# A two-layer decoder with a routed expert layer: context keys and values computed once, and 52 expert tiles planned before the last batch is through

## The chip, the cores and the metric

One core of one Trainium2 chip. The time is the device time of the whole kernel in microseconds (us). The program runs on one core, so there are no other cores to compare with.

## The reference, cut to what matters

The input x is [16, 256, 256] (batches, tokens, features), the context is [16, 77, 256]. Six sub-layers follow each other, each as x = x + f(layernorm(x)):

```python
x = x + windowed_attention(norm(x), L0_attn_W*)             # 16 heads of 16, a window of 9 tokens
x = x + cross_attention(norm(x), ctx, L0_xattn_*)            # keys and values: ctx @ Wk + bk, ctx @ Wv + bv
x = x + ternary_linear(norm(x), packed_weight)               # int8-like activations, ternary weights
x = x + causal_linear_attention(norm(x), L1_attn_W*)         # rope, elu + 1, running sums
x = x + cross_attention(norm(x), ctx, L1_xattn_*)            # the same context, other weights
# the expert layer:
probs = softmax(h @ router_w.T); weights, indices = top_k(probs, 2); weights /= weights.sum + 1e-6
h13 = h @ w13[e]; gate, up = split(h13); y = (silu(gate) * up) @ w2[e]     # e in 8, 256 -> 1024 -> 512 -> 256
x = x + sum over the two chosen experts of weight * y
```

Everything is float32 but the ternary layer. Each of the 4096 tokens goes to two of the eight experts, so there are 8192 rows of expert work.

## The kernel before, in words

**Layers (build_layers).** The 16 batches go through four stages, each with buffers, semaphores and two PSUM banks of its own: A (windowed attention), C0 (first cross attention and the ternary layer), L (linear attention) and C1 (second cross attention and the routing). In pass `it` stage A works on batch it, C0 on it-1, L on it-2, C1 on it-3 (`LAG`), so that passes -1 to 18 exist; passes 4 to 14 are one hardware loop. Each stage is a Python generator that yields after each piece. For each engine a string (`ORDER`) says in which order the pieces of the stages are put into its queue: a, b, c, d are A, C0, L, C1; capitals are the heads of the next batch (its layer norm and first projections). Engines run their queues strictly in that order, and wait by semaphore.

**Context.** In the head of each C0 and C1 batch TensorE computes keys (L715) and values (L719, L725) of that batch's context, ScalarE evicts them (L495, L501), GpSimd spreads the keys over head blocks (`kbd`, L378), VectorE writes `vtail` (L1029); SyncE loads the context itself ahead (L262, L265).

**Routing.** The tail of C1 (`route`, L1206 to L1246) finds for each token two experts and the rows it gets in `sorted_rows` in DRAM, a region of 4224 rows for each expert; `next_row` holds the next free row of each. Four indirect DMAs of GpSimd (L405) write the rows of a batch.

**Experts (build_experts).** A second block with its own buffers. The first block ends in a barrier of all engines. Then VectorE makes a plan (L1467 to L1497): which expert and which 128 rows each of NJ = 72 tiles takes, from the counts of all 16 batches. GpSimd writes rows of padding (L1339, L1342) behind each expert's last row. SyncE loads the expert weights, two experts ahead. ScalarE loads a tile's 128 rows (L1417). For tile j TensorE's queue holds: transposes of the rows (`psH`, L1372), transposes of tile j-1's inner rows (`psT`, L1378), gate and up products (`gu`, L1387), the down product of tile j-1 (`psY`, L1398). The lines that set the order are:

```python
if tile_here:                  # step(j): rows of tile j
    landed(pe, h_in, j, q); ... pe.transpose(psH...)      # L1372
if tile_before: ... pe.transpose(psT, inner of j-1)        # L1378
if tile_here:
    pe.wait_ge(hT_sb, j + 1); ... pe.matmul(gu[:, q, g])   # L1387
if tile_before: ... pe.matmul(psY)                         # L1398
```

ScalarE copies the transposed rows (L1423) and inner rows (L1430), takes the tanh of the gate (L1433) and scales the result (L1438); VectorE multiplies (L1514, L1519); GpSimd adds the tile's rows to `sum_scratch` in DRAM by an indirect DMA (L1353), one at a time. At the end SyncE copies `sum_scratch` to the output (L1333).

Of the kernel before, what the change touches and what calls it, by code (L numbers as in the profile page):

```python
# [7 lines left out]
F32 = mybir.dt.float32  # L8
# [40 lines left out]
NJ = (2 * B * S) // P + E  # L49
# [68 lines left out]
_CROSS = {"ctx_in": 64, "kv_ps": 2, "ck": 1, "kbd": 2, "vmain": 1, "vtail": 1, "q_ps": 1, "qT": 1, "s_ps": NUNIT,  # L118
# [16 lines left out]
def mega_kernel(nc, a, out):  # L135
    ctx = ExitStack()
    with ctx:
        sb = lambda name, shape, dt=F32: ctx.enter_context(nc.sbuf_tensor(name, shape, dt))
        acc_dram = nc.dram_tensor("sum_scratch", [B * S + P, D], F32).ap()
        v_dram = nc.dram_tensor("v_scratch", [SPAD, D], F32).ap()  # L140
        hs_dram = nc.dram_tensor("sorted_rows", [E * CAP + P, ROW], F32).ap()
# [3 lines left out]
        build_layers(nc, ctx, a, acc_dram, v_dram, hs_dram, tab, table, next_row)  # L145
        build_experts(nc, a, acc_dram, hs_dram, tab, table, next_row, out)

def build_layers(nc, held, a, acc_dram, v_dram, hs_dram, tab, table, next_row):

    with ExitStack() as ctx:
# [18 lines left out]
                  ("pT", [P, NU, WIN]), ("oT", [P, KD, S]), ("x_out", [P, TB, D]), ("small", [P, 160])),  # L170
            "C": (("h", [P, TB, D]), ("hT", [P, KD, S]), ("qT", [P, KD, S]), ("crep", [P, KD, P + TAIL]), ("ck", [P, KD, SC]),
# [8 lines left out]
        }  # L180
        for i, name in enumerate(STREAMS):
            t = {n: sb(f"{n}_{name}", shape) for n, shape in BUFFERS[name[0]]}
# [4 lines left out]
            T[name] = t  # L187
        tA, tC0, tL, tC1 = (T[n] for n in STREAMS)
        tC0["xa"] = sb("xa_C0", [P, TB, D])
        tC0["hq"] = sb("hq_C0", [P, TB, D], BF16)  # L190
        tC0["hTb"] = sb("hTb_C0", [P, KD, D], BF16)
# [4 lines left out]
        maski = tC0["qT"][:, 0, 0:TB * SC].rearrange("p (t s) -> p t s", t=TB).bitcast(I32)  # L196

# [5 lines left out]
        init_pe = sem("init_pe")  # L203
        N_CONST = 10
# [15 lines left out]
        def run(eng, engine, stages, it):  # L220

            programs = {}
            for name, turn in zip(STREAMS, "abcd"):
# [4 lines left out]
            for turn in ORDER[engine]:  # L228
                if turn in programs:
                    next(programs[turn])  # L230
            for program in programs.values():
                assert next(program, "end") == "end", (engine, it)

        def iterate(eng, engine, stages):

            for it in range(-1, max(LAG.values()) + 1):
                run(eng, engine, stages, it)
            with eng.Fori(max(LAG.values()) + 1, B - 1) as it:
                run(eng, engine, stages, it)
            for it in range(B - 1, B + max(LAG.values())):  # L240
                run(eng, engine, stages, it)
# [5 lines left out]
        def _(sp):  # L247
            sp.dma_start(tab[:, :], a["tables"]).then_inc(consts_in, 16)
            for q in range(4):
# [10 lines left out]
            def load_ctx(t, batch):  # L260
                for lo, n_c in ((0, SC), (SC, P - SC)):
                    sp.dma_start(t["crep"][:, :, lo:lo + n_c], a["ctxT"][bass.ds(batch, 1), :, :, 0:n_c]  # L262
                                 .rearrange("o p k s -> (o p) k s")).then_inc(t["sem"]["ctx_in"], 16)
                for k in range(KD):
                    sp.dma_start(t["crep"][:, k, P:P + TAIL].rearrange("p (r s) -> p r s", r=NP4),  # L265
                                 a["ctxT"][bass.ds(batch, 1), :, k, P - SC:SC].rearrange("o p s -> (o p) s").unsqueeze(1)
                                 .broadcast_to([P, NP4, REST])).then_inc(t["sem"]["ctx_in"], 16)
# [4 lines left out]
            for t in (tC0, tC1):  # L272
                load_ctx(t, 0)
# [1311 lines left out]
```

## Time and profile before

| what | us |
|---|---|
| median of 3 runs (lowest, highest) | 1956.32 (1948.24, 1966.58) |
| the profiled execution, device time | 1956.34 |
| its span, first to last instruction | 1954.5 |
| TensorE busy, share of the span | 1669.5, 85% |
| VectorE, ScalarE, GpSimd busy | 1029.7, 790.9, 588.4 |
| granted TensorE clock, mean | 0.918 |

### The profile page before, as it was taken

Reading aid. Unit: us, or ns where it says so; the run is one execution under the profiler, and the core shown is the slowest. Engines: PE = TensorE matmul, PEld = TensorE weight load, DVE = VectorE, ACT = ScalarE, POOL = GpSimd, SP = SyncE. Lnnn points to the kernel's source line nnn. Section 1 sums busy time; section 2 is a strip of 40 time slices with the busy share of each in tenths; the row PEclk is TensorE's granted clock in tenths of the full one; section 3 lists DMA queues with packets and bytes.
Section 4 is the critical chain, followed back from the end, with each engine's and each line's share of the span. In section 5 each row is a group of like instructions: output and inputs, shape, how many; then the busy total and the mean of one; then the engine's idle time right before and its main releaser. Section 6 shows DMA issues by size and latency. Waiting matters only on the chain. (4 is left out here: it accounts for less than half of the span.)

```text
span 1954.5 us, 32647 instructions
## 1 busy us (share of the span) xinstructions
PE 1669.5 (85%) x10232; PEld 1276.8 (65%) x10233; DVE 1029.7 (53%) x2922; ACT 790.9 (40%) x1890; POOL 588.4 (30%) x908
## 2 busy tenths in 40 slices
PE   2679989999999999999999999877519999999995
PEld 2567778787787787777877877655305555555553
DVE  2256668667676675676766866653222323232321
ACT  1324635636446356364463563431102232323231
POOL 2121342432423414424234244132022222222221
PEclk9778999989999898998998999877559999999997
DMA  4010111111111111111111111000063222222224
GB/s 132 18 18 14 29 33 20 36 34 18 26 29 28 31 18 36 35 18 26 29 28 31 18 35 27 7 16 17 6 264 76 41 41 41 41 41 40 41 40 105
DMA packets 187408, 77.27 MB, mean 40 GB/s; under 512 B 151025, under 2 KB 181953, under 8 KB 185569
## 3 DMA queue, kind: packets, MB, share of 16 engines
q1 hardware_dynamic: 163120, 47.91, 10.7%
q0 software_dynamic: 13872, 19.16, 5.8%
q10 hardware_dynamic: 10368, 9.59, 1.9%
q8 instruction: 27, 0.44, 0.1%
q14 instruction: 21, 0.16, 0.0%
HBM read 49.06 MB, written 31.75 MB: 41 GB/s over the span
## 5 line engine op out<-in xcount | busy, mean ns | idle before, releaser
L1387 PE MATMUL gu<-w,hT 128*128 x576 | 268.0, 609 | 31.8 <-ACT hT L1423 31.5
L1387 PEld LDWEIGHTS gu<-w,hT 128*128 128x128 f32 x576 | 104.4, 191 | 153.0 <-issue 153.0
L1514 DVE SCALAR_TENSOR_TENSOR gated<-th,gu 128x512 f32<-128x512 f32 x72 | 49.5, 687 | 281.6 <-ACT th L1433 281.6
L395 POOL TENSOR_TENSOR s_C<-s_C,small_C 128x616 f32<-128x616 f32 x64 | 77.9, 1217 | 393.8 <-DVE small_C L1055 393.8
L760 PE MATMUL ps<-vmain_C,pT_C 128*128 128x34 f32 x1024 | 136.7, 280 | 14.9 <-ACT pT_C L533 13.1
L760 PEld LDWEIGHTS ps<-vmain_C,pT_C 128*128 128x128 f32 x1024 | 132.2, 201 | 23.9 <-ACT pT_C L533 23.1
L1398 PEld LDWEIGHTS psY<-w,innerT 128*128 128x128 f32 x576 | 109.6, 190 | 45.9 <-issue 34.9
L1398 PE MATMUL psY<-w,innerT 128*128 x576 | 136.2, 380 | 0.8 <-ACT innerT L1430 0.8
L525 ACT ACTIVATE s_C<-s_C 128x512 f32<-128x512 f32 x128 | 82.1, 642 | 111.4 <-DVE s_C L1059 66.8
L1353 POOL DMA_INDIRECT sum_scratch<-y,to x72 | 112.1, 1558 | 34.4 <-issue 34.4
L1438 ACT ACTIVATE y<-psY,gate 128x256 f32<-128x256 f32 x72 | 34.1, 473 | 215.9 <-PE psY L1398 215.9
L1352 POOL TENSOR_TENSOR ticks<-tab 128x1 f32<-128x1 f32 x72 | 13.6, 189 | 330.2 <-ACT y L1438 327.8
L635 PE MATMUL ps<-hT_C,w 128*128 128x256 f32 x256 | 93.4, 528 | 21.9 <-ACT hT_C L446 21.9
L218 POOL TENSOR_TENSOR small_C<-tab 128x1 f32<-128x1 f32 x80 | 15.4, 193 | 313.9 <-DVE small_C L974 162.1
L745 PE MATMUL ps<-kbd_C,qT_C 64*128 64x308 f32 x512 | 97.9, 478 | 8.2 <-DVE o_C L1072 4.9
L690 PE MATMUL ps<-pT_A,vw_A 128*128 128x96 f32 (+2 forms) x704 | 90.8, 289 | 11.8 <-DVE pT_A L1015 11.8
L690 PEld LDWEIGHTS ps<-pT_A,vw_A 128*128 128x128 f32 x704 | 87.8, 205 | 15.0 <-issue 14.8
L532 ACT ACTIVATE pT_C<-ps 128x512 f32<-128x512 f32 x128 | 76.1, 594 | 53.1 <-PE ps L754 53.1
L635 PEld LDWEIGHTS ps<-hT_C,w 128*128 128x128 f32 x256 | 64.1, 263 | 43.5 <-ACT hT_C L446 32.1
L753 PE MATMUL ps<-tab,s_C 128*128 128x128 f32 x512 | 83.4, 290 | 9.8 <-DVE s_C L1063 5.1
L674 PE MATMUL ps<-kg_A,qbd_A 128*128 128x64 f32 x704 | 86.7, 276 | 0.2 <-ACT kg_A L466 0.2
L674 PEld LDWEIGHTS ps<-kg_A,qbd_A 128*128 128x128 f32 x704 | 82.2, 192 | 6.9 <-DVE s_A L1000 5.4
(257 smaller groups left out, 3794.7 us busy)
## 6 DMA issues: line engine op xcount, KB each, us to landing
hin<-sorted_rows ACTq DMA_DIRECT2D x72, 130.0 KB, 2.1
w<-in_w SPq DMA_DIRECT2D x8, 1024.0 KB, 7.1
vw_A<-v_scratch SPq DMA_DIRECT2D x256, 22.0 KB, 2.1
w<-in_proj SPq DMA_DIRECT2D x4, 1024.0 KB, 8.7
x_A<-in_x SPq DMA_DIRECT2D x16, 256.0 KB, 2.9
v_scratch<-v_A SPq DMA_DIRECT2D x16, 256.0 KB, 2.1
sum_scratch<-x_out_C SPq DMA_DIRECT2D x16, 256.0 KB, 2.2
w<-in_w SPq DMA_DIRECT2D x8, 512.0 KB, 8.2
```

The lines of the kernel that those rows point to most:

```text
L395: pool.tensor_tensor(t["s"][:, u % 2], t["s"][:, u % 2], mx.unsqueeze(2).broadcast_to([P, HH, SC]), ALU.subtract).then_inc(s["shift_p"], 1)
L525: act.activation(pairs[:, :, 0:P], pairs[:, :, 0:P], ACT.Exp, scale=DH ** -0.5)
L532: act.activation(t["pT"][:, 0:NP4 * P], t["ps"][:, 0, :], ACT.Copy)
L635: last = pe.matmul(t["ps"][:, bank, at:at + S], w[:, mat, k, half * P:(half + 1) * P], t["hT"][:, k, :], start=(k == 0), stop=(k == KD - 1))
L674: last = pe.matmul(t["ps"][:, b % 2, u % 8 * 2 * WIN:(u % 8 + 1) * 2 * WIN], t["qbd"][:, half, j].rearrange("p h q -> p (h q)"), t["kg"][: ...
L690: return pe.matmul(dst, t["vw"][:, j, half * P:(half + 1) * P], pT[:, j + 1 - n_j:j + 1, half, :, RADIUS:RADIUS + n_q], start=True, stop=True)
L745: last = pe.matmul(t["ps"][:, g, 0:HG * SC], t["qT"][rows, half, tile * P:(tile + 1) * P], t["kbd"][rows, half], start=True, stop=True)
L753: pe.transpose(t["ps"][:, 0, r * P:(r + 1) * P], flat[:, r, 0:P], ident)
L760: pe.matmul(o[:, r * 2 * DV:(r + 1) * 2 * DV], t["pT"][:, r * P:(r + 1) * P], t["vmain"][:, half * NP4 + r], start=(r == 0), stop=False, s ...
L1353: pool.indirect_dma_start(acc_dram[:, :], bass.IndirectOffsetOnAxis(ap=to[:, q:q + 1], axis=0), y[:, q], None, compute_op=ALU.add).then_in ...
L1387: last = pe.matmul(gu[:, q, g], hT[:, q, k], w13[:, bass.ds(e, 1), k, g * FF:(g + 1) * FF].rearrange("p o n -> p (o n)"), start=(k == 0), ...
L1398: last = pe.matmul(psY[:, r, 0:D], innerT[:, r, c], w2[:, bass.ds(e, 1), c, :].rearrange("p o n -> p (o n)"), start=(c == 0), stop=(c == N ...
```

## The change

- **Context once.** In passes -1 and 0 TensorE computes keys and values of all 16 contexts for both cross attentions: 28 steps (`KV_STEPS`, 16 of keys with 308 columns, 12 of values), interleaved with the first batch by strings of their own (`FILL`). ScalarE evicts each and stores it to DRAM. After that SyncE loads, for each batch and stage, `kbd`, `vmain` and `vtail` with 14 DMAs (before: 4 DMAs of context). Eight matmuls for each head, their evictions and the spreading are gone from the passes. `ORDER` is new for all engines.
- **No barrier, weights in freed buffers.** One block. Buffers are laid out so that experts 0 to 3 fit into stage A's, and 4 to 7 into A's `x_out` and L's. SyncE loads the first four ahead of pass 16 and the others at the start of pass 18, when L is through; the tile loop's own buffers lie over C0's.
- **A plan in two parts.** At the start of the last pass (18, where only C1 of batch 15 is left) VectorE plans N_SURE = 52 tiles out of the full blocks of 128 rows that 15 batches gave; the other N_LATE = 19 are planned when batch 15 is counted. NJ is 71, not 72. Padding is written by SyncE before batch 15's rows are.
- **Eight tiles in the last pass** (`N_DRAIN`): their pieces ("x" in the `DRAIN` strings) are interleaved with C1's pieces ("d") of batch 15, the late plan is "p". The rows of batch 15 are written only after the rows of tiles 6 and 7 have been loaded; the load of tile 8 waits for batch 15's rows.
- **Next tile's rows early.** For tile j TensorE's queue now holds gate and up of j, row transposes of j+1, down of j-1, inner transposes of j. Row and inner transposes share the bank `psT`.

```diff
-NJ = (2 * B * S) // P + E
+N_SURE = ((2 * (B - 1) * S - E * (P - 1)) // P) // 2 * 2
+NJ = (2 * B * S) // P + E - 1
+N_LATE = NJ - N_SURE
+N_DRAIN = 8
...
             programs = {}
+            if isinstance(it, int) and it in FILL:
+                programs["x"] = context
+            if isinstance(it, int) and it == LAST:
+                programs["x"], programs["p"] = tiles, late
...
+                for r in range(NP4):
+                    sp.dma_start(t["vtail"][r * REST:(r + 1) * REST, :, r, 0:DH],
+                                 halves[bass.ds(batch * SC + (P - SC), REST), :, r, 1]).then_inc(sems["v_in"], 16)
...
                     if head:
-                        if not isinstance(n, int) or n + 1 < B:
-                            after(sp, t, "kv_ps", n, 2)
-                            load_ctx(t, n + 1)
+                        if first(n):
+                            sp.wait_ge(all_out[i], 16 * KV_OUTS)
+                        after(sp, t, "o_ps", n, 0)
+                        load_ctx(t, i, n)
...
+                        if isinstance(n, int) and n == B - 1:
+                            pool.wait_ge(padded, 16 * (E + 1))
+                            for j in (N_EARLY - 2, N_EARLY - 1):
+                                landed(pool, h_in, j, j % 2)
...
-                        after(pe, t, "ctx_in", n, 64)
                         after(pe, t, ("x_out", "pos")[i], n, 0)
-                        for half in range(KD):
-                            for k in range(KD):
-                                pe.matmul(t["ps"][:, 1, half * SC:(half + 1) * SC], w[:, (X0K, X1K)[i], k, half * P:(half + 1) * P],
-                                          t["crep"][:, k, 0:SC], start=(k == 0), stop=(k == KD - 1))
...
+            def step(j, q):
+                for _ in gate_up(j, q):
+                    pass
+                rows_T(j + 1, 1 - q)
+                down(j - 1, 1 - q)
+                inner_T(j, q)
+
+            pe.wait_ge(plan_step, PLAN_SURE + PLAN_LATE)
+            with pe.Fori(0, (NJ - 1 - N_DRAIN) // 2) as i:
+                step(2 * i + N_DRAIN, 0)
+                step(2 * i + N_DRAIN + 1, 1)
...
+DRAIN = {
+    "SP": "d",
+    "Pool": "dddxdxxxdxxxx",
+    "ScalarE": "dddddxxdxdxdxxdxxxxdxxdxxdxxxxxxxxxxxxxxxxxxx",
+    "TensorE": "ddddddddxxdxdxdxxdxdxxdxxxxxdxxdxxxdxxxxxxxxxxxxxxxxxxxxx",
...
+FILL = {
+    -1: {"SP": "A", "Pool": "A", "ScalarE": "AAxxxxxxx", "TensorE": "Axxxxxxx", "VectorE": "AA"},
+    0: {"SP": "aaBA", "Pool": "aBA", "ScalarE": "axxxxaxxxxaxxxxxaxxxxaxxxxBBABA",
+        "TensorE": "axxaxxxaxxaxxaxxxaxxaxxaxxxaxxBBA", "VectorE": "aaaaaaaaaBBAA"},
+}
```

## Rows read from the trace of the kernel before

**Rows 1.** The page: the span in 40 equal slices, TensorE and its clock
```profile
PE   2679989999999999999999999877519999999995
PEclk9778999989999898998998999877559999999997
```
**Rows 2.** Busy time by window; start:end, length, engines (x instructions), clock, DMA share, GB/s
```profile
28.00:68.00 40.00, 24.73 (x127) 22.19 (x127) 8.95 (x10) 8.49 (x20) 2.56 (x1) 0.79 0.11 16
656.00:733.00 77.00, 72.08 (x543) 59.98 (x542) 54.83 (x155) 40.62 (x102) 27.73 (x46) 0.98 0.14 28
1205.00:1282.00 77.00, 64.52 (x425) 49.73 (x424) 44.71 (x140) 31.90 (x79) 25.20 (x43) 0.87 0.06 16
1386.00:1418.00 32.00, 15.73 (x56) 12.35 (x57) 8.31 (x39) 5.08 (x12) 1.50 (x5) 0.50 0.03 9
1421.00:1460.00 39.00, 1.00 (x3) 0.63 (x4) 9.39 (x30) 0.38 (x1) 12.81 (x13) 0.50 0.69 272
1525.00:1923.00 398.00, 370.86 (x1344) 224.58 (x1342) 116.41 (x366) 118.62 (x246) 106.49 (x122) 1.00 0.26 40
```
**Rows 3.** The tile x_out_L: stage L's residual, min/median/max ns, first and last start
```profile
L981 DVE TENSOR_TENSOR x_out_L<-ps,x_out_C x16: 691/692/692, 194.6 to 1351.3; 128x512 f32<-128x512 f32 x16
```
**Rows 4.** Timeline of a steady pass's head: start, length, instruction, idle before it
```profile
657.80 1.02 PE L715 MATMUL ps<-crep_C,w 128*128 128x77 f32 x8
...
659.98 1.89 PE L643 MATMUL ps<-w,oT_A 128*128 128x256 f32 x8
...
661.70 1.01 PE L715 MATMUL ps<-crep_C,w 128*128 128x77 f32 x8
...
666.12 0.66 PE L628 MATMUL ps<-tab,h_C 128*128 128x128 f32 x4 [2.07 <-ACT h_C L438]
```
**Rows 5.** Timeline of the fill: first transposes, and stage A's first residual
```profile
28.34 1.09 PE L628 MATMUL ps<-tab,h_A 128*128 128x128 f32 x4 [11.71 <-ACT h_A L438]
...
67.99 0.69 DVE L981 TENSOR_TENSOR x_out_A<-ps,x_A 128x512 f32<-128x512 f32 x1 [12.78 <-PE ps L643]
```
**Rows 6.** Timeline of the seam: last row numbers, first gate product
```profile
1420.53 0.17 DVE L1246 CAST posi_C<-small_C 128x2 int32<-128x2 f32 x1
...
1459.66 5.59 PE L1387 MATMUL gu<-w,hT 128*128 x8 [0.67 <-ACT hT L1423]
```
**Rows 7.** Timeline of the last pass: batch 15's fourth scores, and its ranks
```profile
1384.27 1.40 PE L745 MATMUL ps<-kbd_C,qT_C 64*128 64x308 f32 x4 [0.63 <-DVE o_C L1072]
...
1417.62 0.61 PE L822 MATMUL ps<-small_C,tab 128*128 128x16 f32 x2 [5.33 <-DVE h_C L1233]
```
**Rows 8.** The chain that ended last, in order of time: gate products of tiles 8 and 71
```profile
1512.52 3.70 PE gu L1387 x8
...
1923.34 3.70 PE gu L1387 x8
```
**Rows 9.** Timeline of one tile in the steady tile loop
```profile
1603.87 3.69 PE L1387 MATMUL gu<-w,hT 128*128 x8 [0.46 <-ACT hT L1423]
...
1607.40 1.89 PE L1398 MATMUL psY<-w,innerT 128*128 x8
...
1607.69 0.69 DVE L1519 SCALAR_TENSOR_TENSOR inner<-gated,gu 128x512 f32<-128x512 f32 x1 [0.49 <-PE gu L1387]
...
1609.13 0.38 PE L1372 MATMUL psH<-tab,hin 128*128 128x128 f32 x2
...
1609.87 0.38 ACT L1423 ACTIVATE hT<-psH 128x256 f32<-128x256 f32 x1
...
1610.39 3.70 PE L1387 MATMUL gu<-w,hT 128*128 x8 [0.44 <-ACT hT L1423]
```
**Rows 10.** Timeline of SyncE: issue of the 16 window loads of stage A
```profile
40.94 7.95 SPq L294 DMA_DIRECT2D vw_A<-v_scratch  x16
```
**Rows 11.** The page: DMA issues, KB each, median us from issue to landing
```profile
vw_A<-v_scratch SPq DMA_DIRECT2D x256, 22.0 KB, 2.1
sum_scratch<-y,to POOLq DMA_INDIRECT x72, 3.8
```

More of the change, by code:

```diff
@@ new lines, in inner_T, with down @@
+            def inner_T(j, q, rows_next=True):
+                pe.wait_ge(inner_sb, j + 1)
+                pe.wait_ge(hT_sb, j + 2 if rows_next else j + 1)
+                if not isinstance(j, int) or j >= 1:
+                    pe.wait_ge(innerT_sb, j)
+                for c in range(NC):
+                    last = pe.transpose(psT[:, c * P:(c + 1) * P], inner[:, q, c * P:(c + 1) * P], ident)
+                last.then_inc(innerT_ps, 1)
+            def down(j, q):
+                e = pe.value_load(plan[0:1, 0, bass.ds(j, 1)], min_val=0, max_val=E - 1)
+                pe.wait_ge(innerT_sb, j + 1)
+                if not isinstance(j, int) or j >= 1:
+                    pe.wait_ge(e_y_sb, j)
+                for c in range(NC):
+                    last = pe.matmul(psY[:, q], innerT[:, q, c], w2(e, c), start=(c == 0), stop=(c == NC - 1))
+                last.then_inc(e_y_ps, 1)
@@ new lines, in tiles, with none @@
+            def tiles():
+                pe.wait_ge(plan_step, PLAN_SURE)
+                rows_T(0, 0)
+                yield
+                for j in range(N_DRAIN):
+                    yield from gate_up(j, j % 2)
+                    rows_T(j + 1, 1 - j % 2)
+                    yield
+                    if j:
+                        down(j - 1, 1 - j % 2)
+                        yield
+                    inner_T(j, j % 2)
+                    yield
+            def none():
+                return
+                yield
@@ L914, in _ @@
+            for _ in gate_up(NJ - 1, 0):
+                pass
+            down(NJ - 2, 1)
+            inner_T(NJ - 1, 0, rows_next=False)
+            down(NJ - 1, 0)
         @block.vector
@@ L1491, in _ @@
[L1491 to L1498 removed]
+                yield
@@ new lines, in late, with step @@
+            def late():
+                yield from count_tiles(True)
+                yield from plan_link(dve.tensor_tensor(e8[:, 1], e8[:, 1], used, ALU.subtract))
+                yield from make_plan(N_SURE, N_LATE, False)
+                assert done[0] == PLAN_SURE + PLAN_LATE, done
+            iterate(dve, "VectorE", {"A": stage_A, "C0": stage_cross(tC0, 0), "L": stage_L, "C1": stage_cross(tC1, 1)}, context(),
+                    tiles(), late())
+            def step(j, q):
+                gate_rows(j, q)
+                inner_rows(j, q)
+                row_gate(j + 1, 1 - q)
+                targets(j, q)
```

730 lines of the change are left out of this document (427 added, 303 removed).

## The prediction

> **What bounds the kernel now.** I read the page's slices first [rows 1]: TensorE is at nine tenths or more from about 150 us to 1220, falls to half and less until 1460, and is full again to 1930. So there are three stages with different limits, and I cut windows to them [rows 2].
>
> In the steady passes TensorE shows 72.1 busy of 77.0 us at a clock of 0.98, while VectorE shows 54.8 and the others less. It has one pause worth the name, 2.07 us in front of the C1 head's transposes, which wait for ScalarE's normalised rows [rows 4]. Stage L's residual starts 16 times between 194.6 and 1351.3 [rows 3], so the 15 passes from pass 3 to 17 take 1156.7 us, 77.1 each. That is the largest piece. But TensorE's work is not all of it: pass 16, where stage A has gone, shows only 64.5 busy and still takes 77 us, because stage C1's own chain (scores, exponents, transposes, values four times over, then routing) has a length that does not shrink with its neighbours.
>
> The last pass has C1 of batch 15 alone: 15.7 busy of 32.0 at a clock of 0.50 [rows 2]. Then comes the seam: the last row numbers at 1420.53, the first gate product at 1459.66 [rows 6], 39 us in which TensorE shows 1.0 [rows 2]. After it the tile loop shows 370.9 of 398 with full clock [rows 2]; the chain that ended last runs through `gu` and `psY` there, with tiles 8 and 71 starting at 1512.52 and 1923.34 [rows 8], so 63 periods take 410.82, 6.52 each.
>
> **Context out of the passes.** From the first L715 at 657.80 to the next group at 659.98 are 2.18 us for one head's 20 recorded matmuls, and the second head shows the same group from 661.70 [rows 4]. Two heads: 4.4 us of a pass. The evictions, `vtail` and `kbd` also stood between the residual and the statistics of the head on VectorE and GpSimd, so part of the 2.07 us goes too, as the new strings put pieces of A and C0 in front of the C1 head; I take 0.8 of it. 5.2 us a pass, 15 passes: 78 us. The ends: if C1's chain sets the pass and only the shorter head helps, about 2.2 us a pass, 33 us; if all of the pause goes too and the stretches at half clock inside a pass get fewer (the 8s and 9s of the clock's slices, [rows 1]), about 7.5 us, 112 us. I take the middle-upper value since the row of the steady pass has TensorE at 0.94 busy with only small pauses.
>
> On how one counts: the matmuls L643 with 256 columns show 1.89 us busy and are followed 1.72 us after their start [rows 4], so I count by starts. The Trainium skill (Trainium Kernel Development and Optimization, Performance Expectations) says that matmul busy time is a bad metric as matmuls are pipelined; the trace agrees by 1.89 against 1.72. By busy time the context would be worth some 10% more.
>
> **What comes in for it: the fill.** 8 recorded matmuls of 256 columns take 1.72 us, 0.215 each [rows 4]. A key step has 4 of 308 columns, 0.26 each by proportion: 16 steps, 16.6 us. The value steps have together 20 blocks of 4 records: 17.2. So 34 us of TensorE at full clock. Stage A's first batch took from 28.34 to 67.99 [rows 5], with TensorE 24.7 busy of 40 at a clock of 0.79 [rows 2]. Stage A's own matmuls are about 20 us by starts at full clock; with 34 they are 54, and some 6 us of pauses and low clock: 60 in place of 39.7, so 20 later. The same fill loses the two or three heads of context of passes 1 and 2 (2.2 us each plus the wait they made) and is denser: 7 back. Net +13; ends +3 (idle TensorE takes more of it) and +30 (half clock for half of the stretch). The 28 stores issue from ScalarE, which shows 8.5 busy of 40 there: no cost. If that cover failed they would cost 0.5 us each, 14.
>
> **SyncE's queue.** It issued 16 + 1 + 1 + 1 + 8 DMAs a pass, now 16 + 1 + 1 + 1 + 28. 16 window loads take 7.95 us, 0.50 each [rows 10], and land in 2.1 [rows 11], the nearest rows to the new loads with their short pieces. 47 x 0.50 is 24 us of a pass of 72. What could wait: C0's loads stand behind the load of x for A, which waits for A's residual. The eight key loads then need 0.5 + 8 x 0.5 + 2.1 = 6.6 us; the way from A's residual through statistics, GpSimd, ScalarE and the projection to the first scores is longer: A's output product is through at 661.70, the C1 head's transposes come at 666.12 [rows 4] and C0's after them, then its projection, 1.7 us, and two evictions, 10 us as an estimate. I take nothing; at 1 us an issue it would be some 2 us a pass.
>
> **The last pass and the seam.** Before, from the last L residual (1351.3) to tile 8's gate product (1512.52) are 161.2 us [rows 3, 8]. Now eight tiles are done by then. Path after the change: to the end of the fourth scores 1384.27 + 1.4 [rows 7], 34.4 us after the residual, less 2.2 for the head's context: 32.2. From there to the ranks at 1417.62 were 32 us with TensorE half idle [rows 2, 7]. Into these the string puts 19 tile pieces: eight half gate products (each 1.77), three down products (1.73), five row and three inner transposes: 22.5 us at full clock. C1's own matmuls there are 15.7 busy at 0.50, so some 8 at full clock; 22.5 + 8 fits in 32, but pieces block each other by up to 1.8 us at nine places and the clock is not full at once: I take 40. After the ranks stand the inner transposes of tile 3 and tiles 4 to 7: 0.4 + 4 x 5.93 (below) = 24.1. In the same time batch 15's rows are written: the writes wait for tile 7's rows, the load of tile 8 waits for the writes, and ScalarE's evictions are queued behind that load. Tile 7's load comes some 5 us after the ranks (a gate product and the row transposes of tile 4 on), lands 2.1 later [rows 11], and four writes at twice the 3.8 of one scatter [rows 11] end at 14.7, where ScalarE would have come to tile 8's load at about 11. TensorE has a tile of work queued meanwhile, so I take 1.2 of the 3.7. Sum: 32.2 + 40 + 24.1 + 1.2 = 97.5 in place of 161.2: **-63.7**. Ends: 91 and 130. The plan (18 links on VectorE, which shows 8.3 busy of 32 there [rows 2]) and the second half of the weights and the padding (6.3 and 3.2 MB, 35 us at the 272 GB/s of the seam [rows 2]) lie beside C1's chain and are needed at its end. If that cover were gone, batch 15's writes, and tile 8 with them, would wait for the rest of the 35.
>
> **The tile loop.** In the tile of 1603.87 the gate products are followed by the down product 3.53 later, that by transposes at 1609.13, and then TensorE waits 0.44 for the rows' copy (ScalarE, 1609.87 to 1610.25) and starts the next at 1610.39 [rows 9]. Row transposes 0.22 and inner ones 0.44 end at 1609.79 by starts, so 0.60 us of each 6.52 is that wait. With the next tile's rows transposed a step early nothing is waited for there. What is late next: the inner rows, ready at 1607.69 + 0.69, 4.5 us after the tile's start, and their transposes now begin 5.48 after it (3.53 + 0.22 + 1.73): 1 us of slack. The bank shared by the two kinds of transposes is freed by one copy of ScalarE early in the step, before 3.53. The scatter's chain: 3.8 to land [rows 11] and some 0.9 to issue, under 5.93. ScalarE's load of rows waits for VectorE's gate, which now comes after the inner rows, at about 5.2; the down product's eviction at 5.8 stands behind it and nothing of TensorE hangs on it for 3.5 us. So 5.93. From tile 8 to the last tile: 62 x 5.93 = 367.7 in place of 410.8: **-43.1**, of which one tile fewer is 6.5. Ends: 62 x 5.83 and 62 x 6.52, so -49 to -6.5. After the last gate product nothing changes (31.2 us to the end of the span).
>
> **Sum.** -78 + 13 - 63.7 - 43.1 = -171.8, on the profiled execution's 1956.3, which is the median's too: **1785 us**.
>
> **Rivals.**
> (a) C1's own chain sets the pass. For: pass 16 at 77 us without stage A [rows 2]. Against: it ran there at a clock of 0.87, and alone, at about half clock, the chain took 69 us, from 1351.3 to 1420.53 [rows 3, 6]. Then 33 in place of 78: 1829. Chance 0.16.
> (b) The last pass stays at half clock. Tiles come between waits, and TensorE alternates. The row of the last pass has 0.50 with half the time busy; the tile loop has 1.00 [rows 2]. Then 19 pieces are 45 us and C1's 16, and of the tiles behind the ranks the first runs slowly: 32 + 65 + 30, 127 in place of 97.5: 1815. Chance 0.10. The Trainium skill (TensorE: Matmul & The Clock Gate, HAM oscillation) has a kernel whose matmul bursts are broken by waits drop back to half clock in each; it would speak for this rival.
> (c) The tile loop keeps its period, as another wait (ScalarE's load behind VectorE's gate, or the shared bank) takes the place of the old one: 62 x 6.52, +37: 1822. For: ScalarE now waits for two things in a row. Against: a slack of 1 us and more everywhere. Chance 0.12.
> (d) Slower than before: SyncE's small loads set the pass. Keys for C0 would come late by the whole difference, in each of 15 passes; slower than before from 171.8 / 15 = 11.5 us a pass on, so 83.4 us and more, which takes 1.8 us an issue (47 a pass) where the row has 0.50 [rows 10]. At 2 us each: 94 a pass, 2115. Chance 0.02.
> (e) More than forecast: the new strings take all pauses, 7.5 us a pass: 1751. Chance 0.12.
> Forecast itself, within 20 us of 1785: 0.48.
>
> **Range.** The unknown sizes (fill -10 to +17, passes, last pass -6 to +30) and the rivals (a), (b), (c), (e), two of them together being rare, give 1740 to 1845; outside of it are (d) and double misses. About 1% is what a measurement of this kernel can tell from no change. Faster by over 1%: 0.95; within: 0.02; slower: 0.03.
>
> **What would show it.** Stage L's residuals 72 us apart; stage A's first residual near 88 and the first L residual near 208; no stretch of idle TensorE after the last row numbers; tile 8's gate product 97 us after the last L residual, with the clock at 1.00 from tile 1 or 2 on; gate products 5.93 apart with no wait for `hT`. Wrong would be: passes still near 75 with longer pauses in front of C1's pieces; scores waiting on the key loads; GpSimd's scatter of tile 0, queued in front of C1's second norm, holding C1 back; ScalarE standing at tile 8's load for more than 5 us.

## The result: 4.2% faster, and 94 us short of the forecast

| | median us (lowest, highest) | ratio to before, 95% interval |
|---|---|---|
| before | 1961.45 (1948.24, 1970.45), 4 runs | |
| changed | 1879.39 (1877.09, 1880.68), 4 runs | 0.9584 (0.9547 to 0.9621) |
| forecast | 1785, range 1740 to 1845 | |

The direction was right, the size was not, and the range did not hold the time. The profiled execution of the changed kernel took 1880.68 us with a span of 1878.8, 75.7 less than the span of before (1954.5). I cut it at the marks of the forecast.

The page's slices, TensorE and its clock, changed kernel:
```profile
PE   3778898988989989889898898987869999999995
PEclk9878898999989999999899998988669999999998
```
Against [rows 1] the seam's hole is gone, but in the steady passes TensorE's busy row shows 8s where it showed only 9s. The same mark as [rows 3], stage L's residual (min/median/max ns, first and last start):
```profile
L1370 DVE TENSOR_TENSOR x_out_L<-ps,x_out_C x16: 691/692/692, 220.6 to 1375.1; 128x512 f32<-128x512 f32 x16
```
That is 1154.4 us for 15 passes, 77.0 each, where before had 1156.7. The other marks are tile 8's gate product at 1474.24 and the last one at 1847.75 (rows below).

| stretch | before | forecast | measured |
|---|---|---|---|
| start to first L residual | 194.6 | +13 | 220.6: +26.0 |
| 15 passes | 1156.7 | -78 | 1154.4: **-2.3** |
| last L residual to tile 8's gate product | 161.2 | -63.7 | 99.2: -62.0 |
| tile 8 to the last tile | 410.8 | -43.1 | 373.5: -37.3 |
| sum | | -171.8 | -75.6 |

So 76 of the 96 us that are missing were missing in the passes.

**The head of a steady pass.** Timeline of the changed kernel around the head of C1 (start, length, instruction, idle before it):
```profile
760.12 1.07 POOL L575 DMA_INDIRECT sorted_rows<-h_C,posi_C  x1 [0.17 <-issue]
...
760.76 0.69 DVE L1370 TENSOR_TENSOR x_out_L<-ps,x_out_C 128x512 f32<-128x512 f32 x1 [0.60 <-PE ps L936]
...
763.12 0.24 DVE L1363 BATCH_NORM_AGGREGATE small_C<-small_C 128x2 f32<-128x6 f32 x2
...
764.20 0.96 POOL L575 DMA_INDIRECT sorted_rows<-h_C,posi_C  x1 [0.31 <-issue]
...
765.18 0.32 POOL L319 TENSOR_TENSOR small_C<-tab 128x1 f32<-128x1 f32 x1
...
766.98 1.09 ACT L639 ACTIVATE h_C<-x_out_L,small_C 128x256 f32<-128x256 f32 x2 [7.11 <-POOL small_C L530]
...
768.22 1.09 PE L921 MATMUL ps<-tab,h_C 128*128 128x128 f32 x4 [4.41 <-ACT h_C L639]
...
769.99 3.78 PE L928 MATMUL ps<-hT_C,w 128*128 128x256 f32 x8 [0.69 <-ACT hT_C L647]
```
The statistics are ready at 763.36. GpSimd, which has to take the reciprocal root, is in the middle of its four writes of sorted rows and gets to it at 765.18. TensorE waits 4.41 us. In [rows 4] it waited 2.07 us at this place, after the context products of two heads had filled the time. The Trainium skill (Perfetto Trace Analysis, DMA Instruction — SWDGE (GPSIMD)) says that the profiled end of such a DMA is the end of descriptor generation, not of the data's way, so the 0.96 to 1.13 us of the four writes are the engine's own. The trace agrees: the next piece starts at 765.18, when the fourth ends at 765.16.

The same place in the kernel before:
```profile
661.98 1.36 POOL L378 TENSOR_TENSOR kbd_C<-ck_C,tab 128x308 f32<-128x308 f32 x2
...
663.30 0.19 POOL L218 TENSOR_TENSOR small_C<-tab 128x1 f32<-128x1 f32 x1
...
664.97 1.09 ACT L438 ACTIVATE h_C<-x_out_L,small_C 128x256 f32<-128x256 f32 x2 [0.69 <-POOL small_C L358]
```
There the root stood behind the four writes and the spreading of C1's keys. The root's result was there at 664.93; ScalarE, which makes the normalised rows, had evicted context products until 664.28. So two ways met at these rows, almost at the same time: GpSimd's queue, and TensorE's products with ScalarE's evictions. Taking one of them away leaves the other.

Five steady passes of each kernel: what TensorE waited for there (us in total, times, longest), and the window (start:end, length, engines with instructions, clock, DMA share, GB/s). Before:
```profile
PE ps L628 <- ACT h_C L438: 10.5, 5, 2.2
346.00:720.00 374.00, 349.15 (x2548) 290.77 (x2547) 261.80 (x703) 199.50 (x493) 137.36 (x226) 0.97 0.14 29
```
Changed:
```profile
PE ps L921 <- ACT h_C L639: 22.0, 5, 4.4
370.00:747.00 377.00, 336.20 (x2409) 275.99 (x2410) 261.14 (x714) 191.75 (x458) 128.47 (x207) 0.95 0.14 26
```
The wait has grown by 2.3 us a pass, and the clock fell from 0.97 to 0.95: as an estimate, 0.02 of a fifth of the window (75.4 us) is 1.5 us of work lost a pass. Together these are some 3.8 of the 4.4 us a pass that the context products took before; the clocks are rounded to 0.01, so the second term is good to about half its size.

**The fill.** TensorE from A's first transposes to its first values, and the residual (the marks of [rows 5]):
```profile
30.41 6.20 PE L1208 MATMUL ps<-at_L,w 128*128 128x308 f32 x16
...
40.76 1.89 PE L928 MATMUL ps<-hT_A,w 128*128 128x256 f32 x8
...
78.08 4.90 PE L983 MATMUL ps<-pT_A,vw_A 128*128 128x32 f32 x22 [9.20 <-DVE pT_A L1404]
...
94.41 0.69 DVE L1370 TENSOR_TENSOR x_out_A<-ps,x_A 128x512 f32<-128x512 f32 x1 [16.43 <-PE ps L936]
```
Seven context steps stand ahead of A's first projection, and later TensorE waits 9.2 us for A's values while other steps are queued behind that wait. From A's first residual to the first L residual are 126.2 us, and before they were 126.6 (67.99 to 194.6): the 7 us that the forecast took back there did not come.

**The last pass.** First gate product, batch 15's ranks, ScalarE's issue of the load of tile 8's rows, TensorE's wait behind it (for ScalarE's copy of inner rows, in front of the transposes of tile 7's rows), and tile 8's gate product (compare [rows 6] and [rows 7]):
```profile
1408.53 3.78 PE L1239 MATMUL ps<-w_experts,hT 128*128 x4 [0.67 <-ACT hT L829]
...
1441.62 0.40 PE L1101 MATMUL ps<-small_C,tab 128*128 128x16 f32 x2 [1.79 <-DVE h_C L1619]
...
1462.14 0.34 ACTq L822 DMA_DIRECT2D hin<-sorted_rows  x1
...
1463.69 0.41 PE L1227 MATMUL ps<-tab,hin 128*128 128x128 f32 x2 [3.42 <-ACT innerT L853]
...
1474.24 3.60 PE L1239 MATMUL ps<-w_experts,hT 128*128 x8
```
Windows of this stretch:
```profile
1375.00:1413.00 38.00, 21.80 (x70) 13.68 (x70) 17.84 (x51) 8.17 (x19) 7.50 (x11) 0.59 0.78 275
1413.00:1474.00 61.00, 54.56 (x217) 34.75 (x216) 27.58 (x120) 17.41 (x38) 16.40 (x22) 0.94 0.21 42
```
**The tile loop.** Two tiles (compare [rows 9]):
```profile
1600.72 3.60 PE L1239 MATMUL ps<-w_experts,hT 128*128 x8
...
1606.86 3.69 PE L1239 MATMUL ps<-w_experts,hT 128*128 x8 [0.16 <-issue]
...
1612.78 3.63 PE L1239 MATMUL ps<-w_experts,hT 128*128 x8
...
1847.75 1.09 PE L1239 MATMUL ps<-w_experts,hT 128*128 x2
```
No wait for `hT` is left. The periods are 6.14 and 5.92 in turn; the longer one has a pause of 0.16 us for which the trace shows no releaser ("issue").

### The profile page after: what moved, and what is told of

It reads as the page before. It is cut to its first block and busy times, and to the rows that moved or that the text cites. A ratio compares the mean times of both kernels' runs of the same rounds, so it can differ in the third digit from the quotient of the medians.

```text
span 1878.8 us, 32851 instructions
## 1 busy us (share of the span) xinstructions
PE 1627.8 (87%) x9842; PEld 1237.3 (66%) x9843; DVE 1016.7 (54%) x2911; ACT 771.9 (41%) x1786; POOL 548.2 (29%) x839
## 5 line engine op out<-in xcount | busy, mean ns | idle before, releaser
L1239 PE MATMUL ps<-w_experts,hT 128*128 x568 | 263.4, 606 | 5.3 <-issue 2.6
L561 POOL TENSOR_TENSOR s_C<-s_C,small_C 128x616 f32<-128x616 f32 x64 | 84.7, 1324 | 413.1 <-DVE small_C L1438 413.1
L1239 PEld LDWEIGHTS ps<-w_experts,hT 128*128 128x128 f32 x568 | 103.2, 192 | 115.5 <-issue 115.3
L1710 DVE SCALAR_TENSOR_TENSOR th<-th,ps 128x512 f32<-128x512 f32 x71 | 48.8, 688 | 208.0 <-ACT th L839 208.0
L1260 PE MATMUL ps<-w_experts,innerT 128*128 x568 | 136.1, 383 | 1.3 <-ACT innerT L853 0.8
L1260 PEld LDWEIGHTS ps<-w_experts,innerT 128*128 128x128 f32 x568 | 103.5, 192 | 13.6 <-issue 2.2
L1433 DVE TENSOR_TENSOR s_C<-ps,tab 128x616 f32<-128x616 f32 x32 | 25.6, 800 | 157.9 <-PE ps L1021 156.4
L921 PE MATMUL ps<-tab,h_C 128*128 128x128 f32 x192 | 42.7, 364 | 76.3 <-ACT h_C L639 76.3
L928 PE MATMUL ps<-hT_C,w 128*128 128x256 f32 x256 | 96.0, 539 | 12.8 <-ACT hT_C L647 12.7
L1021 PE MATMUL ps<-kbd_C,qT_C 64*128 64x308 f32 x512 | 99.2, 476 | 7.6 <-DVE o_C L1455 3.1
L539 POOL TENSOR_TENSOR s_A<-s_A,small_A 128x1408 f32<-128x1408 f32 x16 | 41.0, 2562 | 197.3 <-DVE small_A L1400 197.3
L846 ACT ACTIVATE y<-ps,gate 128x256 f32<-128x256 f32 x71 | 33.7, 474 | 146.0 <-PE ps L1260 74.2
L928 PEld LDWEIGHTS ps<-hT_C,w 128*128 128x128 f32 x256 | 66.6, 274 | 35.0 <-ACT hT_C L647 22.9
```

The costliest lines, as they stand in the source:

```text
L561: pool.tensor_tensor(t["s"][:, u % 2], t["s"][:, u % 2], mx.unsqueeze(2).broadcast_to([P, HH, SC]), ALU.subtract).then_inc(s["shift_p"], 1)
L921: last = pe.transpose(t["ps"][:, bank, kk * S + tile * P:kk * S + tile * P + P], src[:, tile, kk * P:(kk + 1) * P], ident)
L928: last = pe.matmul(t["ps"][:, bank, at:at + S], w[:, mat, k, half * P:(half + 1) * P], t["hT"][:, k, :], start=(k == 0), stop=(k == KD - 1))
L1021: last = pe.matmul(t["ps"][:, g, 0:HG * SC], t["qT"][rows, half, tile * P:(tile + 1) * P], t["kbd"][rows, half], start=True, stop=True)
L1239: last = pe.matmul(gu[:, q, g], hT[:, q, k], w13(e, k, g), start=(k == 0), stop=(k == KD - 1))
L1260: last = pe.matmul(psY[:, q], innerT[:, q, c], w2(e, c), start=(c == 0), stop=(c == NC - 1))
```

## The experiments

Theory: at the head of a pass C1 waits for GpSimd, whose queue is full there, and the context products stood in the shadow of that wait. Rival: TensorE's work sets the pass, and the new part's own costs (its order, its loads) ate the gain. Each time is a median with the ratio to the kernel before, measured beside it; `before` gave 1958.3, 1966.5, 1958.5 and 1962.9 in the four sets. The four runs of the changed kernel lie within 3.6 us of each other (1877.09 to 1880.68), so differences to it of some 5 us and more are read, smaller ones are not. Where a trace's first L residual is compared: kernels with an unchanged start show it from 216.6 to 221.0 (the changed kernel, experiments 10 and 11), so 4 us there are scatter.

**1. The products put back into the changed kernel, sort first.**
```diff
+                        pe.matmul(... wk[:, k, half * P:(half + 1) * P], wv[:, k, 0:SC] ...)   # all eight of each C0/C1 head, old shapes
                         after(pe, t, "norm", n, 1)
```

> The changed kernel with ten matmuls of the old shapes (keys, tail, values; weights as both operands, results overwritten) put back into TensorE's queue in each C0 and C1 head, in front of its wait for the normalised rows. Nobody waits for them. Theory 'hole' (the context products stood in a wait of TensorE for the C1 head, which is as long without them, as GpSimd's four writes of sorted rows and the statistics set it): no slower, between -25 and +5 us, as the wait of 4.4 us in front of the C1 head shrinks to about 0.5 to 2 and the clock falls less often. Rival 'TensorE's work' (the pass is the sum of TensorE's work, the new order wastes what the change saved): 4.4 us in each of some 16 passes, +60 to +70 us.

Measured 1887.56, ratio 0.962 (0.9583 to 0.9657): 8 us more than the changed kernel; the expectation allowed at most 5, the rival wanted 60 to 70. The residuals and the wait:
```profile
L1380 DVE TENSOR_TENSOR x_out_L<-ps,x_out_C x16: 690/692/692, 213.7 to 1385.1; 128x512 f32<-128x512 f32 x16
```
```profile
PE ps L921 <- ACT h_C L639: 10.7, 5, 2.1
```
Passes of 78.1 us, 1.1 more each and 17 in all; the first L residual came 6.9 earlier, more than the scatter and without a known cause, which hides part of it in the total. The products were not free, but over 4 us of work a pass cost 1.1. The wait is back at 2.1: it shrank by 2.3, which is the price of one head. In the trace only C1's products stand ahead of this wait (771.40 to 773.6); C0's stand at 780.73, behind C1's projections, where TensorE does not wait. In the kernel before, both stood ahead of it [rows 4]. What C0's 2.2 us did not cost lies in the clock: 0.97 in the window 370 to 750, against 0.95, which is 1.5 us a pass by the estimate above.

**2. The reverse: most of the products taken out of the kernel before.** From the second batch on, each head issues two of its eight matmuls; keys and values of those batches are then not the reference's. (A head has eight such matmuls, recorded as 16. The forecast's 20 and the ten of the expectations are a miscount of mine; the 2.18 us of [rows 4] are a duration and do not depend on it.)
```diff
-                        for half in range(KD):
+                        for half in range(KD if first(n) else 0):
-                        for k in range(KD):
+                        for k in range(KD if first(n) else 1):
```

> The kernel before, in which the heads of all batches but the first issue 2 instead of 8 matmuls of the context (12 of 20 recorded ones and more left out; keys and values of those batches are then not the reference's), all else, evictions too, as it was. 12 to 14 recorded matmuls are 1.5 us a head, 3 us a pass. Theory 'hole': within 10 us of the kernel before, as GpSimd's writes and kbd end last in front of the C1 head. Rival 'TensorE's work': 3 us in 15 passes, -45 us.

Measured 1976.85, ratio 1.0082 (1.0057 to 1.0106): no faster, but 0.8% slower, and 18 us above the before of its set where the expectation had 10 either way. Its wait and window:
```profile
PE ps L628 <- ACT h_C L438: 25.8, 5, 5.3
346.00:720.00 374.00, 335.12 (x2393) 274.43 (x2393) 257.84 (x701) 198.81 (x494) 133.31 (x221) 0.94 0.14 28
```
By the starts of [rows 4] the six matmuls left out are about 1.5 us of a head's 2.18, 3 of a pass. All of it came back as wait (2.1 to 5.2 us a pass), and the clock fell from 0.97 to 0.94. This alone refutes the step of the forecast. That the lower clock made the kernel slower is likely, but was not tested by itself.

**3. The old orders with the changed kernel** (letters of the removed pieces dropped).
```diff
-    "Pool": "bdddbccbadbdDBCA",
+    "Pool": "dbddbccbadbdDBCA",        # and likewise for the other four
```

> The changed kernel with the order strings of the kernel before for the steady passes, less the letters of the removed pieces. Theory 'hole': the same length within 1.5 us a pass (within 22 us in all), since either order ends in the same wait for the C1 head. Rival 'the new order wastes it': passes near 73 to 74 us, 50 to 60 us faster than the changed kernel.

Measured 1876.2, ratio 0.957 (0.9531 to 0.9609): no difference that can be told, with passes of 76.9 us (L residuals from 214.1 to 1367.8). In five passes (370 to 747) TensorE waited 26.2 us for normalised rows at the head, 5.2 a pass, at a clock of 0.93. The new order neither made nor lost the time.

**4. The first root ahead of the sort.**
```diff
-    "Pool": "bdddbccbadbdDBCA",
+    "Pool": "bdddbccbadbDdBCA",
```

> The changed kernel with one letter moved in GpSimd's order: the head of C1 (its rstd) ahead of the four indirect writes of the batch before. Theory 'hole': the statistics were ready at 763.4 and GpSimd came to them at 765.2, so the normalised rows come 1.8 us earlier in each pass, the wait falls from 4.4 to about 2.6, and with it part of the stretches at half clock: -1.8 to -3.5 us a pass, -27 to -50 us in all. Rival 'TensorE's work': the wait is refilled elsewhere, within 8 us of the changed kernel.

Measured 1919.45, ratio 0.978 (0.9743 to 0.9818): 40 us slower, against the expectation. GpSimd, ScalarE and TensorE:
```profile
865.21 1.09 POOL L575 DMA_INDIRECT sorted_rows<-h_C,posi_C  x1 [0.17 <-issue]
...
866.16 1.08 PE L921 MATMUL ps<-tab,h_C 128*128 128x128 f32 x4 [2.96 <-ACT h_C L639]
...
870.12 0.20 POOL L319 TENSOR_TENSOR small_C<-tab 128x1 f32<-128x1 f32 x1
...
871.91 1.09 ACT L639 ACTIVATE h_C<-x_out_A,small_C 128x256 f32<-128x256 f32 x2 [4.03 <-POOL small_C L530]
```
C1's head came earlier, 6.0 us after the residual (860.15) in place of 7.5, as meant. But the sort's 5 us now stood ahead of C0's root (870.12, statistics ready at 865.85), and C0, L and A were late instead: passes of 79.7 us (L residuals from 219.3 to 1414.8). My theory had named one head; it is the queue of all four.

**5. The sort behind all four roots.**
```diff
-    "Pool": "bdddbccbadbdDBCA",
+    "Pool": "bdddbccbadbDBCAd",
```

> The changed kernel with GpSimd's four writes of sorted rows moved behind the reciprocal roots of all four heads (before: in front of all four). If GpSimd's queue at the head of a pass, the sort's 5 us, is what sets the pass: the C1 head comes 1.5 us earlier and the others are not held as they were when the sort stood second, so 1 to 4 us a pass less, 15 to 60 us in all. If the pass is set by C1's own chain of scores, exponents and values, and the sort's place only shifts a wait: within 8 us either way. If the next pass's first pieces on GpSimd are now held by the sort: slower by up to 30.

Measured **1839.19**, ratio 0.9366 (0.9325 to 0.9406): 40 us faster than the changed kernel, by one letter moved. GpSimd's root starts as soon as the statistics are there, and the sort comes when nobody waits for it:
```profile
747.46 0.20 POOL L319 TENSOR_TENSOR small_C<-tab 128x1 f32<-128x1 f32 x1 [15.13 <-DVE small_C L1363]
...
750.79 0.63 PE L921 MATMUL ps<-tab,h_C 128*128 128x128 f32 x4 [2.96 <-ACT h_C L639]
...
755.96 1.09 POOL L575 DMA_INDIRECT sorted_rows<-h_C,posi_C  x1 [0.16 <-issue]
```
```profile
L1370 DVE TENSOR_TENSOR x_out_L<-ps,x_out_C x16: 690/692/693, 219.2 to 1335.3; 128x512 f32<-128x512 f32 x16
```
```profile
PE ps L921 <- ACT h_C L639: 14.8, 5, 3.0
```
Passes of 74.4 us. TensorE still waits 3.0 us for C1's rows in each: what is left is the way from the statistics through root and rows. C1's transposes come 6.0 us after the residual, as in experiment 4, in place of 7.5; C0's come 10.7 after it, in place of 12.8.

**6. The products back, with the sort last.** Experiment 1's edit on top of 5's.

> The changed kernel with the sort last, and ten products of the old shapes back in each C0 and C1 head (inputs are weights, results are overwritten). With the sort first the same products cost 8 us. If they were free there because TensorE stood behind the sort: now 1 to 4 us a pass, 20 to 60 us over the changed kernel with the sort last (1839), so 1860 to 1895. If TensorE has room at the head anyway: under 12 us.

Measured 1875.58, ratio 0.9561 (0.9514 to 0.9608): 36 us more than experiment 5, for the same products that cost 8 with the sort first.
```profile
L1380 DVE TENSOR_TENSOR x_out_L<-ps,x_out_C x16: 690/692/692, 214.2 to 1374.7; 128x512 f32<-128x512 f32 x16
```
```profile
PE ps L921 <- ACT h_C L639: 3.5, 5, 0.7
```
The passes are 77.4 us, 3.0 more. The wait shrank from 3.0 to 0.7 us, by the same 2.3 as in experiment 1, so C1's products hid in it here too. The difference between 3.0 and 1.1 us a pass is not in this wait. It goes with the clock: here 0.97 to 0.96 (windows 360 to 735 and 370 to 762), there 0.95 to 0.97, 0.03 of some 75 us, 2.3, as an estimate. By this estimate the products were cheap with the sort first in part because the clock rose; with the sort last it had nothing to win back.

**7. The sort last in the kernel before.**
```diff
-    "Pool": "dbddbccbadbdDDBBCA",
+    "Pool": "dbddbccbadbDDBBCAd",
```

> The kernel before, context still computed in every head, with GpSimd's four writes of sorted rows moved behind the roots and key spreading of all heads: the fourth corner of a square whose others are before (77.1 us a pass), changed (77.0) and changed with the sort last (74.4). If GpSimd's queue at the head of a pass was the limit and the context stood in its shadow: with the queue out of the way the context comes on the path, so the pass stays within 1 us of 77.1 and the whole within 15 us of the kernel before; the context's removal is then worth 2 us a pass and more with the sort last, and nothing with it first. If the sort's place is worth the same in both: 74.5 a pass, 40 us less.

Measured 1968.8, ratio 1.0056 (1.003 to 1.0083). The residuals, and ScalarE's rows for C1:
```profile
L981 DVE TENSOR_TENSOR x_out_L<-ps,x_out_C x16: 690/692/692, 195.8 to 1369.8; 128x512 f32<-128x512 f32 x16
```
```profile
749.18 1.10 ACT L438 ACTIVATE h_C<-x_out_L,small_C 128x256 f32<-128x256 f32 x2
```
The root was ready at 748.18, but ScalarE came to the rows a microsecond later and without a pause: it had stood 3.36 us for TensorE's context products of C0 and then evicted them. This is the other of the two ways, and it now ends last. Why the pass became no shorter at all, though C1's transposes came 7.7 us after the residual in place of 8.6, the runs do not show.

The square, us a pass:

| | sort first | sort last |
|---|---|---|
| context in the passes | 77.1 | 78.3 |
| context once | 77.0 | 74.4 |

Each entry is one trace, and a pass of the same code can differ: experiment 9, whose layers are those of the kernel before, shows 77.6. Either edit alone gives next to nothing; together they give 2.7 us a pass. With the sort last the removal of the whole context work is worth 3.9 (3.8 by the medians: 129.6 us less the 73.3 that the other stages gave), of the 5.2 in the forecast.

**8. The fill reordered.** Three steps in place of seven ahead of A's first projections, the others where TensorE stood.
```diff
-    "ScalarE": "AAxxxxxxx", "TensorE": "Axxxxxxx"
+    "ScalarE": "AAxxx", "TensorE": "Axxx"
-    "TensorE": "axxaxxxaxxaxxaxxxaxxaxxaxxxaxxBBA"
+    "TensorE": "axaxxaxxaxaxxaxxxxxxxxxxxaxxaxxaxxBBA"
```

> The changed kernel with three context steps in place of seven ahead of stage A's first projections, and the others moved between A's pieces and behind the point where TensorE stood 9 us for pT of A's first batch. All 28 steps are still done before stage L starts. If the mis-sized fill is a matter of where the steps stand: stage A's first residual at about 84 in place of 94, the first L residual some 8 to 12 us earlier, and 8 to 12 us less in all. If the fill is set by TensorE's sum of work or by the stores of the keys and values: within 4 us of the changed kernel.

Measured 1865.65, ratio 0.9498 (0.9458 to 0.9538): 14 less than the changed kernel.
```profile
81.84 0.69 DVE L1370 TENSOR_TENSOR x_out_A<-ps,x_A 128x512 f32<-128x512 f32 x1 [12.17 <-PE ps L936]
```
The first L residual came at 209.3, 14.7 after that of [rows 3]: so 11 of the 26 us were where the steps stood, give or take the scatter of 4.

**9. The next tile's rows early, alone, in the kernel before.** The queue of each tile in the changed kernel's order, 72 tiles, separate banks, all else as before.
```diff
+            def step(j, q):
+                gate_up(j, q)
+                rows_T(j + 1, 1 - q)
+                down(j - 1, 1 - q)
+                inner_T(j, q)
```

> The kernel before, with one part of the change alone: in the expert tiles TensorE's queue holds gate and up of tile j, row transposes of j+1, down of j-1, inner transposes of j (the two kinds of transposes keep a bank each), and ScalarE and VectorE follow. Layers, context, seam and 72 tiles stay. If the 0.44 us wait for the rows' copy was what made a tile 6.52 us, and the changed kernel's 6.02 comes from this order alone: gate products about 6.0 apart, some 70 x 0.5 = 35 us less (1920 to 1926). If part of the changed kernel's shorter tile comes from the shared bank or the other buffers, or the gain is taken back elsewhere: under 20 us.

Measured 1918.04, ratio 0.9777 (0.9727 to 0.9826): 44 us less, more than I expected. Its tiles:
```profile
1603.05 3.60 PE L1382 MATMUL gu<-w,hT 128*128 x8
...
1608.95 3.69 PE L1382 MATMUL gu<-w,hT 128*128 x8
```
5.90 and 5.92 us in turn, as in the forecast (5.93).

**10. A loop of four tiles in the changed kernel.**
```diff
-            with pe.Fori(0, (NJ - 1 - N_DRAIN) // 2) as i:
-                step(2 * i + N_DRAIN, 0)
-                step(2 * i + N_DRAIN + 1, 1)
+            with pe.Fori(0, 15) as i:
+                for u in range(4):
+                    step(4 * i + N_DRAIN + u, u % 2)
```

> The changed kernel with the tile loop's body four tiles long in place of two, on TensorE, ScalarE and VectorE (GpSimd's stays). The gate products stand 5.92 and 6.14 us apart in turn, the longer one where the loop jumps back. If the jump costs TensorE that time: half of the jumps gone, 15 of 31 times 0.2 to 0.4 us, so 3 to 6 us less. If the longer period belongs to one of the two buffers (a bank, a queue) and not to the jump: no difference, within 1.5 us.

Measured 1870.67, ratio 0.9533 (0.9494 to 0.9573): 9 less.
```profile
1600.17 3.60 PE L1239 MATMUL ps<-w_experts,hT 128*128 x8
...
1605.99 3.60 PE L1239 MATMUL ps<-w_experts,hT 128*128 x8
...
1612.12 3.69 PE L1239 MATMUL ps<-w_experts,hT 128*128 x8
...
1618.04 3.60 PE L1239 MATMUL ps<-w_experts,hT 128*128 x8
```
Now three of four tiles start 5.82 to 5.92 us after the one before and one takes 6.13, so the pause goes with the loop's end. Two tiles of the loop of two take 12.06 us, and tiles written out one by one take 5.82 each (tiles 5 to 6 and 7 to 8 of the changed kernel): 0.42 us more for each jump. From tile 8 to the last tile are 366.96 us in place of 373.5, 6.5 of the 9; the rest lies ahead of the first L residual, within its scatter. The loops of TensorE, ScalarE and VectorE were lengthened together, so that the jump is TensorE's own is likely and not shown apart.

**11. The tiles of the last pass behind C1's pieces.**
```diff
-    "TensorE": "ddddddddxxdxdxdxxdxdxxdxxxxxdxxdxxxdxx...",
+    "TensorE": "dddddddddddddddddxxxxxxxxxxxxxxxxxxxxx...",      # ScalarE likewise; VectorE: the sure plan, C1's pieces, then the tiles'
```

> The changed kernel with the pieces of the last pass not interleaved: on TensorE and ScalarE all of C1's pieces of batch 15 stand first, then the eight tiles; VectorE makes the sure plan beside C1 and takes the tiles' pieces after C1's. Barrier, reloading and the wait for the late plan stay gone. In the changed kernel tile 8's gate product comes 99.2 us after the last L residual. C1 alone took 69 us from there before the change; with 2 less for the context, about 3 for the first rows and 8 x 5.9 for the tiles that is 119: 20 us more than the changed kernel (1900) if the interleaving is worth what the forecast gave it. If the tiles in between only slow C1 down (waits of up to 1.8 us at each place, the clock) the gain is under 5 us.

Measured 1903.33, ratio 0.9681 (0.964 to 0.9722): 24 more.
```profile
1439.60 0.61 PE L1101 MATMUL ps<-small_C,tab 128*128 128x16 f32 x2 [5.34 <-DVE h_C L1619]
...
1497.66 1.88 PE L1239 MATMUL ps<-w_experts,hT 128*128 x4
```
(The last row is tile 8's gate product, its first half as the window cut it.) Batch 15's ranks come 64.2 us after the last L residual (1375.4) and tile 8 after 122.2. With the tiles between they come after 66.6 and 99.2: 19 pieces of tiles delay C1 by 2.4 us and bring tile 8 forward by 23.

**12. Experiments 5, 8 and 10 together.**

> The changed kernel with the sort last, the reordered fill and the loop of four tiles together. Measured by themselves against the changed kernel: -40, -14 and -9 us. They lie in different stages; if they add up: 1879 - 63 = 1816. If the fill's gain and the passes' share something (the phase in which the first passes start): up to 10 us less gain.

Measured **1821.28**, ratio 0.929 (0.926 to 0.9319). The three add up to within 5 us. This is the best version: 137 us under the kernel before, 58 under the changed one.

## Why the prediction was wrong, step by step

**Context out of the passes (-78, measured -2.3): the step that failed.** I counted what the products took of TensorE about right (with the sort last the products alone are worth 3.0 us a pass, the whole context work 3.9), but took TensorE at 0.94 busy as the limit and the pause of 2.07 us as a remnant that would shrink. It was the other way round: the pause was the end of a wait for C1's rows that had started right behind the L residual, and the products stood inside it. The row named ScalarE's `h_C` as the one waited for. Followed one link further, ScalarE waited for GpSimd's root, and that stood behind four writes of 0.96 to 1.08 us and the spreading of the keys. Taking work out of a wait made the wait longer (2.1 to 4.4, and 2.1 to 5.2 in experiment 2), and what was left of the gain went with the clock. I also held for the forecast that the evictions and key spreading would leave the way to the statistics; the root did start 1.3 us sooner after the residual (4.42 us, before 5.74), and TensorE's transposes 1.1 us sooner (7.46, before 8.56); that is all that the head gained.

Rival (a) had the right kind of cause with 0.16 of the chance, but the wrong place and size: it priced the shorter head at 2.2 us a pass, from C1's chain as a whole. Even its 1829 was too low. That C1's head ends in a wait, not in TensorE's work, is what experiments 1, 2, 4 and 5 show; that the lost clock is worth the rest is an estimate from rounded clocks.

**The lower end.** I ended the passes' gain at 33 us and gave no reason why it could not be nothing, though the row of pass 16 (64.5 busy, still 77 us) showed that less work need not shorten a pass. With an end at zero the forecast becomes 1863, and 1880 with the fill's own upper end.

**The fill (+13, measured +26): mis-sized.** Two terms missed. A's first batch took 26.4 us longer (residual at 94.41, before 67.99) where I had 20, since the order of the steps was not read against A's own chain; with them reordered it took 13.9 longer (experiment 8). And the 7 us that I took back behind it did not come: from A's residual to the first L residual are 126.2 us, 127.5 in experiment 8, 126.6 before. That the +14.7 of experiment 8 is close to the +13 of the forecast is luck: both terms were 6 to 8 us too large there, with opposite signs.

**The last pass and the seam (-63.7, measured -62.0): held, in part by luck.** The inner terms were off in opposite directions: ranks after 66.6 us (72.2 forecast), from there to tile 8 32.6 (25.3 forecast), of which 3.42 are the wait at tile 8's load. I had worked out 3.7 for it and then taken 1.2. (The 19 pieces add up to 21.8 us and not 22.5; the 40 that I took for the stretch was an allowance anyway.) Experiment 11 shows what the interleaving is worth. The clock showed 0.59 until the first tiles and 0.94 from then on, so rival (b) did not come about: the tiles filled the waits. The Trainium skill (TensorE: Matmul & The Clock Gate, HAM oscillation) describes bursts that start cold after each wait. The trace agrees where I had not looked for it, at the head of a steady pass: the projections behind the wait of 4.41 us took 3.78 us, and the same eight recorded matmuls 1.89 in the fill at full clock.

**The tile loop (-43.1, measured -37.3): nearly.** The new order alone gives 5.91 (experiment 9), and 5.82 where tiles are written out; in the changed kernel's loop the jump adds 0.42 for each two tiles, which I had not counted, so a tile takes 6.02 on average. Before, the periods were even (6.53 and 6.52), so if the jump cost anything it lay beside the wait for the rows. Why the loop of two in experiment 9 has at most 0.18 for it is open; the address of each weight block is computed differently there, which was not tried by itself. Rivals (c), (d) and (e) did not come about: no wait took the old one's place, and the eight key loads were issued in 3.83 us (from 764.79), 0.48 each where (d) needed 1.8.

## What to carry to other kernels

Work that sits between the start of a wait and its end can be nearly free, however busy its engine looks: here removing 4.4 us a pass gained 0.15. Before pricing a removal, find the next wait behind the removed instructions on their engine and follow its chain to an engine that really works, through more than one link. At a point where several lanes meet, read the queue of the engine that serves them all. Moving what only stores a result to its end gave 40 us here, and nothing while the context was still computed in the passes. If two edits lie on the two arms of a wait, test them together as well as alone.

## What the runs showed of the hardware

- Less work on TensorE bought no time and a lower clock: with the products reduced the clock of five passes fell from 0.97 to 0.94, and the kernel took 0.8% longer (experiment 2).
- Four indirect DMAs of 128 rows held GpSimd for 5.0 us (0.96 to 1.13 each and 0.30 between), and the root queued behind them waited until the last had ended.
- The end of a hardware loop's body of two tiles showed as 0.42 us on TensorE in the changed kernel, and as at most 0.18 in experiment 9's loop; the cause of the difference is open.
- The projections behind a wait of 4.41 us ran at half clock (3.78 us in place of 1.89).
